# A mixture-of-experts kernel: routed tokens in one group of 111 tiles instead of two of 63, results kept by expert and gathered back by class

**Profile.** How to read it: one execution, slowest core, us unless ns; L and a number is a source line. 1 busy time by engine, 2 the same in 40 slices (tenths; PEclk the granted TensorE clock), 3 DMA queues, 4 the chain that set the end, 5 groups by cost and what they waited for, 6 DMA issues and landing times. The chain is left out here.

```text
span 3312.9 us, 60871 instructions
## 1 busy us (share of the span) xinstructions
PE 2917.5 (88%) x18186; PEld 2556.1 (77%) x18248; DVE 2044.5 (62%) x5416; ACT 1815.7 (55%) x4653; POOL 1550.9 (47%) x1910
## 2 busy tenths in 40 slices
PE   6999999987699908999999999599999999779991
PEld 4888888876699806887878888488888888668981
DVE  6555555557456637777777777555555555655663
ACT  4555555544466506676666676455555555446660
POOL 2535344442346666575565665223233232244675
PEclk9999999999999958999999999799999999989996
DMA  2202021112645530000000000000000000254563
GB/s 72 88 14 84 28 77 35 54 66 85 251 125 154 148 100 20 1 20 8 17 11 3 18 1 1 26 14 14 15 14 14 14 1 1 85 207 151 148 173 105
DMA packets 121610, 204.09 MB, mean 62 GB/s; under 512 B 22338, under 2 KB 94660, under 8 KB 114884
## 3 DMA queue, kind: packets, MB, share of 16 engines
q0 software_dynamic: 26752, 91.55, 9.1%
q1 hardware_dynamic: 58096, 75.23, 6.7%
q10 hardware_dynamic: 36436, 33.19, 3.0%
HBM read 140.13 MB, written 59.78 MB: 60 GB/s over the span
## 5 line engine op out<-in xcount | busy, mean ns | idle before, releaser
L556 POOL TENSOR_TENSOR f2at_e<-f2at_e,f2at_rden 128x512 f32<-128x512 f32 (+3 forms) x256 | 176.7, 722 | 477.8 <-DVE f2at_rden L998 477.8
L556 POOL TENSOR_TENSOR f1at_e<-f1at_e,f1at_rden 128x512 f32<-128x512 f32 (+3 forms) x256 | 176.6, 720 | 366.6 <-DVE f1at_rden L998 366.6
L556 POOL TENSOR_TENSOR aa_e<-aa_e,aa_rden 128x512 f32<-128x512 f32 (+3 forms) x256 | 212.6, 859 | 172.6 <-DVE aa_rden L1005 172.6
L829 ACT ACTIVATE f2at_e<-f2at_s_ps,f2at_nmax 128x512 f32<-128x512 f32 (+3 forms) x256 | 132.9, 526 | 126.9 <-DVE f2at_nmax L972 126.9
L829 ACT ACTIVATE f1at_e<-f1at_s_ps,f1at_nmax 128x512 f32<-128x512 f32 (+3 forms) x256 | 132.9, 525 | 126.2 <-DVE f1at_nmax L972 126.2
L989 DVE CUSTOM_DVE_ANT_0 aa_e<-aa_s_ps,block_mask 128x512 f32<-128x512 f32 (+3 forms) x256 | 115.5, 489 | 121.9 <-PE aa_s_ps L82 121.9
L1353 POOL DMA_INDIRECT f2m_zg<-zrows,f2m_rows x126 | 121.5, 964 | 119.7 <-DVE f2m_cw_tile L1838 93.0
L1353 POOL DMA_INDIRECT f1m_zg<-zrows,f1m_rows x126 | 120.6, 957 | 119.3 <-DVE f1m_cw_tile L1838 93.0
L972 DVE TENSOR_REDUCE f2at_nmax<-f2at_s_ps 128x1 f32<-128x512 f32 (+3 forms) x256 | 113.1, 483 | 100.7 <-PE f2at_s_ps L682 100.6
L972 DVE TENSOR_REDUCE f1at_nmax<-f1at_s_ps 128x1 f32<-128x512 f32 (+3 forms) x256 | 113.1, 483 | 100.3 <-PE f1at_s_ps L682 100.2
L1015 DVE TENSOR_TENSOR f2at_pt_lo<-f2at_t_ps,f2at_pt_hi 128x384 fp32r<-128x384 f32 (+1 forms) x192 | 103.7, 596 | 96.4 <-ACT f2at_pt_hi L847 96.4
(11 more groups left out here) (489 smaller groups left out, 12056.9 us busy)
## 6 DMA issues: line engine op xcount, KB each, us to landing
wsplit<-f1at_split_cut POOLq DMA_DIRECT2D x16, 1088.0 KB, 5.3
f1m_ws<-wsplit SPq DMA_DIRECT2D x16, 1088.0 KB, 10.1
f2m_ws<-wsplit SPq DMA_DIRECT2D x16, 1088.0 KB, 10.1
yrows<-f1m_yo ACTq DMA_DIRECT2D x126, 128.0 KB
yrows<-f2m_yo ACTq DMA_DIRECT2D x126, 128.0 KB
f1at_split_raw<-wraw_in POOLq DMA_DIRECT2D x18, 608.0 KB, 6.3
wshared<-f1at_split_cut POOLq DMA_DIRECT2D x2, 1088.0 KB, 5.0
f1m_sh<-wshared SPq DMA_DIRECT2D x1, 2176.0 KB, 8.2
```

Of the source, the lines that this page charges most:

```text
L556: last = pool.tensor_tensor(w, w, rden[:, n % 2, int(linear), i:i + 1].to_broadcast([P, WIDTH[i]]), ALU.mult)
L829: last = act.activation(e[:, buf, E_AT[i]:E_AT[i] + WIDTH[i]], s_ps[:, (SU * n + unit) % S_BANKS, start:start + WIDTH[i]], ACT.Exp, bias=n ...
```

**Old kernel.**

| | us |
|---|---|
| median of three executions | 3317.9 (3311.8 to 3320.23) |
| profiled execution | 3314.71 |
| its span | 3312.9 |
| TensorE busy | 2917.5 (88%) |
| VectorE busy | 2044.5 (62%) |
| ScalarE busy | 1815.7 (55%) |
| GpSimd busy | 1550.9 (47%) |

**Reference program.**

```python
def _L0_ffn_ref(hidden_states, ...):          # E, K, I = 16, 6, 176
    h = rmsnorm(x, ln1_w)
    ...                                       # causal softmax attention, 16 heads of 128
    x = x + ao
    t = rmsnorm(x, ln2_w).reshape(-1, d)
    probs = jax.nn.softmax(t @ gate_w.T, axis=-1)
    topv, topi = jax.lax.top_k(probs, K)
    topv = topv / jnp.sum(topv, axis=-1, keepdims=True)
    cw = zeros((T, E)).at[arange(T)[:, None], topi].add(topv)
    g = einsum('td,eid->eti', t, eg_w); u = einsum('td,eid->eti', t, eu_w)
    routed = einsum('eti,edi,te->td', silu(g) * u, ed_w, cw)
    shared = silu(t @ sg_w.T) * (t @ su_w.T) @ sd_w.T
    return x + (routed + shared).reshape(b, s, d)

x = x + 0.5 * _L0_ffn_ref(_layernorm(x), ...)   # x: (4, 512, 256)
x = x + _L0_attn_ref(_layernorm(x), ...)        # block softmax + linear attention
x = x + 0.5 * _L0_ffn_ref(_layernorm(x), ...)   # the same weights
```

**Change tried.** One group of tokens replaces the two halves: 111 tiles instead of 126. Each expert has a region of its own in yrows (16 tiles), into which its tiles are stored unscaled, copied out of PSUM by VectorE. A token's six results are gathered in six classes, by rising expert; class k starts when expert 10 + k is stored. The token's weight is applied as the row is added to x. The weights of 16 experts share ten places; the later ones wait for an earlier expert's tiles. TensorE reads two register values per tile instead of one, and ScalarE one for each store. The gather ring has 72 places instead of eight. The rows of yrows are cleared by 21 DMAs during the first attention. Separately, the hybrid attention takes its score groups in another order, and VectorE's feature steps are cut in parts.

```diff
-HALF_SLOTS = (HALF * P * TOPK + EXPERTS * (P - 1)) // P
-SLOT_TILES = 2 * HALF_SLOTS
+SLOT_TILES = (TOKENS * TOPK + EXPERTS * (P - 1)) // P
-ZG, AHEAD, YO, HOT, BACK = 8, 6, 4, 4, 8
-BACK_FROM, BACK_ADD = 74, 72
+CLEAR_TILES, CLEARS = 14, 21
+ZG, YO, HOT, LANDED = 56, 4, 4, 16
+W_SLOTS = 10
+RING = TILES + ZG
-RESIDENT_FIRST = 2
+RESIDENT_FIRST = 3
-S_UNITS = [[3], [2], [1, 0]]
+SOFTMAX_UNITS = [[3], [2], [1, 0]]
+LINEAR_UNITS = [[2], [3], [1, 0]]
...
+            def clear(at):
+                if side:
+                    rows = clear_tiles[bass.ds(at, CLEAR_TILES * P), :].rearrange("(n p) d -> p n d", p=P)
+                    sp.dma_start(rows, zero[:, :].unsqueeze(1).to_broadcast([P, CLEAR_TILES, D])).then_inc(tiles_cleared, 16)
...
-                features(g, 0, n + 1)      # linear_step
+                feature_sum(g, 0, n + 1)
                 turned_lo(g, n - 1)
+                q_features(g, n + 1)
                 local_max(g, n)
                 v_step(g, n, last)
-                features(g, 1, n + 1)
+                feature_sum(g, 1, n + 1)
+                k_features(g, n + 1)
                 invert_local(g, n)
+                k_features_lo(g, n + 1)
...
             for e in range(RESIDENT_FIRST, EXPERTS):
+                if e >= W_SLOTS:
+                    end = sp.value_load(tile_end[0:1, e - W_SLOTS:e - W_SLOTS + 1], min_val=1, max_val=SLOT_TILES + 1)
+                    sp.wait_ge(scaled, end)
                 fetch(e)
-                confirm(e - 2)
+                if e > RESIDENT_FIRST:
+                    confirm(e - 1)
...
+            def room(n):
+                if n >= RING:
+                    old = n - RING
+                    if old < SLOT_TILES:
+                        pool.wait_ge(x_turned, old + 1)
+                    else:
+                        pool.wait_ge(x_summed, old - SLOT_TILES + 1)
+                if n >= LANDED:
+                    pool.wait_ge(gathered[n % LANDED], 16 * (n // LANDED))
...
-                pool.tensor_tensor(hot_e[:, t % HOT, :, :], iota_tile.unsqueeze(1).to_broadcast([P, TOPK, HALF_SLOTS]),
+                pool.tensor_tensor(hot_e[:, t % HOT, :, :], iota_tile.unsqueeze(1).to_broadcast([P, TOPK, SLOT_TILES]),
...
-            pool.tensor_tensor(onehot[:, :, 1:EXPERTS], reached[:, :, 0:EXPERTS - 1], reached[:, :, 1:EXPERTS],
-                               ALU.subtract).then_inc(one_hots_done, 1)
-            for i in range(AHEAD, SLOT_TILES):
+            for i in range(TILES, SLOT_TILES):
                 gather(i)
-                if 0 <= i - BACK_FROM < HALF * TOPK:
-                    bring_back(i - BACK_FROM)
-            for c in range(HALF * TOPK, TILES * TOPK):
-                bring_back(c)
+            for k in range(TOPK):
+                e = EXPERTS - TOPK + k
+                end = pool.value_load(tile_end[0:1, e:e + 1], min_val=1, max_val=SLOT_TILES + 1)
+                pool.wait_ge(stored_tiles, end)
+                pool.tensor_tensor(one[:, :], one[:, :], one[:, :], ALU.mult).then_inc(returning, 1)
+                pool.wait_ge(returning, k + 1)
+                for c in range(TILES * k, TILES * k + TILES):
+                    bring_back(c)
...
-            for i in range(SLOT_TILES + 2):      # TensorE
+            for i in range(SLOT_TILES + 3):
+                if i < SLOT_TILES:
+                    e1 = pe.value_load(expert1[0:1, i:i + 1], min_val=1, max_val=EXPERTS)
+                    where[i] = pe.value_load(w_slot[0:1, 0, i:i + 1], min_val=0, max_val=W_SLOTS - 1)
+                if 0 <= i - 2 < SLOT_TILES:
+                    turn_h(i - 2)
                 turn_z(i + 1)
-                where[i] = up(i)
-                turn_h(i - 1)
-                down(i - 2, where.pop(i - 2))
+                up(i, e1, where[i])
+                down(i - 3, where.pop(i - 3))
...
             def store_out(i):
-                s, n = divmod(i, HALF_SLOTS)
-                act.wait_ge(scaled, i + 1)
-                act.dma_start(yrows[s][1 + P * n:1 + P * n + P, :], yo[:, i % YO, :]).then_inc(y_out[i % YO], 16)
+                tile = act.value_load(y_tile[0:1, i:i + 1], min_val=0, max_val=Y_TILES - 1)
+                act.wait_ge(scaled, i + 2)
+                act.dma_start(y_place(tile), yo[:, i % YO, :]).then_inc(y_out[i % YO], 16)
+
+            def confirm_store(i):
+                act.wait_ge(y_out[i % YO], 16 * (i // YO + 1))
+                act.sem_inc(stored_tiles, 1)
...
-            def scale_out(i):                    # ScalarE
-                act.activation(yo[:, i % YO, :], bank[:, R_Y[i % 2], 0:D], ACT.Copy,
-                               scale=cw_tile[:, i % ZG:i % ZG + 1]).then_inc(scaled, 1)
+            def copy_out(i):                     # VectorE
+                dve.tensor_copy(yo[:, i % YO, :], bank[:, R_Y[i % 2], 0:D]).then_inc(scaled, 1)
...
             def add_back(c):
-                t, j = divmod(c, TOPK)
-                dve.tensor_tensor(x[:, t, :], x[:, t, :], y[:, c % BACK, :], ALU.add).then_inc(x_summed, 1)
+                k, t = divmod(c, TILES)
+                j = TOPK - 1 - k
+                landed(dve, SLOT_TILES + c)
+                dve.scalar_tensor_tensor(out=x[:, t, :], in0=ring(SLOT_TILES + c), scalar=cw_of[:, t, j:j + 1], in1=x[:, t, :],
+                                         op0=ALU.mult, op1=ALU.add).then_inc(x_summed, 1)
...
-            for i in range(SLOT_TILES + 1):      # VectorE
-                ...
-                if 0 <= i - BACK_ADD < HALF * TOPK:
-                    add_back(i - BACK_ADD)
-            for c in range(HALF * TOPK, TILES * TOPK):
+            for i in range(SLOT_TILES + 4):
+                h_low(i - 2)
+                z_low(i + 1)
+                copy_out(i - 4)
+                sort_returns(i - 4)
+                gate_up(i)
+            for c in range(RETURNS):
                 add_back(c)
```

More of the change, by code:

```diff
@@ L412, in attention_phase @@
     ident, ident_bf, causal_bf, local_bf, block_mask, bo = consts
+    S_UNITS = LINEAR_UNITS if linear else SOFTMAX_UNITS
     (wqk_hi, wqk_lo, wv_hi, wv_lo, wo_hi, wo_lo, phi_sc), (w_loads, phi_load, w_views) = weights
@@ L510, in _ @@
                     load(0, piece, count)
+                    clear(CLEAR_TILES * P * n)
+                    n += 1
             with sp.Fori(1, GROUPS) as g:
-                for piece, count in LOADS:
+                for k, (piece, count) in enumerate(LOADS):
                     load(g, piece, count)
+                    clear(g * (CLEAR_TILES * P * NP) + CLEAR_TILES * P * (n + k - NP))
+            if side:
+                sp.wait_ge(tiles_cleared, 16 * CLEARS)
         def split_piece(split, g, n, last):
@@ L883, in step @@
                     act.sem_inc(proj_hi, 1)
+                if projects and linear:
+                    q_features_hi(g, n + 1)
                 if SPLIT_STEP.get(n) == "v":
@@ L1200, in moe_phase @@
             ("ms", "rms_std", "rrms", "squares", "rowmax", "rowsum", "rsum", "topsum", "rtop"))
[L1201 to L1205, removed]
+        tiles_i = sb("tiles_i", [P, 2, EXPERTS], I32)
+        tiles_n = sb("tiles_n", [P, EXPERTS])
+        cum = sb("cum", [P, 5, EXPERTS + 8])
+        base1 = sb("base1", [P, EXPERTS])
+        reached = sb("reached", [P, EXPERTS])
+        table = sb("table", [P, 2])
         expert1 = sb("expert1", [1, SLOT_TILES], I32)
+        y_tile = sb("y_tile", [1, SLOT_TILES], I32)
+        tile_end = sb("tile_end", [1, EXPERTS], I32)
+        w_slot = sb("w_slot", [1, 2, SLOT_TILES], I32)
+        w_slot_f = sb("w_slot_f", [1, 2, SLOT_TILES])
         rows = sb("rows", [P, SLOT_TILES], I32)
-        onehot = sb("onehot", [P, SLOT_TILES, EXPERTS])
-        zg = sb("zg", [P, ZG, ZROW])
+        slot1, cw, y_slot1, y_shift = (sb(name, [P, TILES, EXPERTS]) for name in ("slot1", "cw", "y_slot1", "y_shift"))
+        shift = sb("shift", [P, EXPERTS])
+        y_slot8 = sb("y_slot8", [P, TILES, 8])
+        y_row = sb("y_row", [P, TILES, TOPK], I32)
+        same = sb("same", [P, TPS, TOPK, EXPERTS])
+        cw_of = sb("cw_of", [P, TILES, TOPK])
         zT_hi, zT_lo = (sb(f"zT_{s}", [P, 2, KT * P], F32R) for s in ("hi", "lo"))
@@ L1239, in moe_phase @@
         lT = over("lT", [2 * EXPERTS, 2, SEQ])
-        logits, left1, shifted, ex, sel, cw, slot1 = (
-            over(name, [P, TILES, EXPERTS]) for name in ("logits", "left1", "shifted", "ex", "sel", "cw", "slot1"))
+        logits, left1, shifted, ex, sel = (
+            over(name, [P, TILES, EXPERTS]) for name in ("logits", "left1", "shifted", "ex", "sel"))
         mask = over("mask", [P, TILES * EXPERTS], BF16)
@@ L1250, in moe_phase @@
         hot_a = over("hot_a", [P, HOT, TOPK, P], F16)
[L1251 to L1254, removed]
+        hot_e = over("hot_e", [P, HOT, TOPK, SLOT_TILES])
+        hot_b = over("hot_b", [P, HOT, TOPK, SLOT_TILES], F16)
+        pad_part = over("pad_part", [P, SLOT_TILES])
```

(135 more changed lines are left out.)

259 lines of the change are left out of this document (128 added, 131 removed).

**Estimate beforehand.** It took TensorE to bound the routed expert stages at 2.22 us per tile. About -60 us per stage, twice -120, with -10 in linear attention and +2 for clearing, gave 3190 us, range 3148 to 3245.

**Outcome.** Run time went up by 0.63%.

The kernel became slower: 3336.94 us (3331.99 to 3341.8) against 3317.9 us, a ratio of 1.0063 with a 95% interval of 1.0046 to 1.0079. The span of the profiled execution is 3335.4 us against 3312.9 us, 22.5 us more.

A forecast was written before the change was run, and what follows sets the result against it.

The forecast's parts named there:

- The pace: Routed expert loops: TensorE-bound at 2.22 us per tile; 126 tiles become 111, saving 33 us per stage.
- small gains at both ends: Routed loops: token rows fetched before gathers back save 6 us late; seven weight loads first, not fourteen, save 8 us at the start.
- the strongest way to the other side: Routed loops: second register load per tile stalls TensorE's queue, pace 2.22 to 2.8 us, costing 133 us: 3325 us.
- the rival: Routed loops: the second register load stalls TensorE, 3325 us; chance of any slower outcome 0.03.
- The tail: First gather to last add: 62 us before, about 45 us after, with gathers at 1.26 us; gain 16 us.
- Routing: Routing stage: hot_e from 378 to 666 columns, GpSimd 1.16 to about 2.0 us; net +3 us.
- The hybrid attention: Linear attention: TensorE waits 36.0 us for VectorE's denominators; the new order may give back 10 us.
- The clearing of the result rows: First attention: adds DMA that should stay hidden; +2 us.

**Why the prediction was wrong.**

**The main cause is the second register load that TensorE makes for each tile.** The change lets experts share ten weight places, so TensorE reads the place as well as the expert. With two loads a tile takes 2.76 us, in the new order of the step and in the old. With one it takes 2.08 us in the new order and 2.33 in the old, and with none 2.01 in the new. With the expert of each tile written in as a constant, which takes out one of the two loads, the changed kernel took 3222.96 us, 114 us less than its 3336.94 and clearly faster than before; with one load added to the old kernel that took 3427.76 us, 114 us more than beside it. Where the loads stand does not matter: moved together to another place 3339.7 us, set apart 3335.59 us.

- *The pace.* The prediction let the old 2.22 us per tile stand for the 111 tiles, which with small gains at both ends made each loop 47 us shorter. This is the step that failed. TensorE's products did become fewer (63.5 us less busy), but a tile with two loads takes 2.76 us, so each loop became 11 to 13 us longer. The prediction named this as the strongest way to the other side, with a pace of 2.8 us and 3325 us (its own terms, 3190 + 133, give 3323). But it gave only 0.06 to all outcomes that are not clearly faster, and no reason for setting the rival aside. The old kernel's one load left TensorE busy for 49.86 of 50 us; that shows that one load fitted, and not that a second would.
- *The tail.* The prediction expected it 16 us shorter per phase, with gathers and adds side by side at the full pace of the gathers. This step failed too: the tail became 2.6 us shorter in the first phase and 1.5 us longer in the second. While VectorE adds rows that have landed, with two SBUF operands and no gap, one gather by GpSimd takes 24.64 us in the first phase and 26.22 in the second, instead of 0.96, and those behind it start late. With the second operand read from PSUM, in the last phase alone, every gather took 0.96 us and that tail 48.6 instead of 75.0 us.
- *The two together.* With one load taken out the changed kernel took 3222.96 us, 33 us above the 3190 forecast, and even that nearness is in part luck: the loops were 62 us shorter than before, more than the 47 forecast, and the tails 14 and 16 us longer, where 16 less was forecast.
- *Routing.* Forecast +3 us per phase, measured +5.6 and +15.4. GpSimd's step for the wider lists takes 1.48 us per token tile, less than the 2.0 expected, but the pairs of token tiles came every 6.4 us or later instead of every 5.34. This stage scatters: over the changed kernel and the six programs made from it the first routing took 117.5 to 120.2 us and the second 117.9 to 123.3, over the old kernel and the one made from it 107.9 to 112.0. So the true size is some 10 us per phase, and the gap between the two phases is mostly scatter.
- *The hybrid attention.* The direction was right and the size too small: 23.9 us shorter, where 10 were forecast. With the old order put back alone the time rose to 3354.56 us. The wait that the prediction went by, for VectorE's denominators, did fall by about 10, from 36.0 to 25.1 us; one that it did not name, ahead of the product with the values, fell from 40.7 to 3.6.
- *The clearing of the result rows* fits the forecast of +2 us: the first attention took 3.8 us more. No run took the clearing out alone.

**What to carry to other kernels.**

An engine's datapath can be the bound, and so can the stream of instructions that feeds it. A register read that leaves no trace of idle time may still have used the last slack, as the one load per tile did here, so before adding one per tile, add a useless one to the old kernel and look at the pace. Adds that are saved up for the end are not free either: run together, with two SBUF operands each, they held up one of the very gathers that the last of them need, for some 25 us. And a releaser in the waits is inferred: where the engine named was done long ago by the code's own counts, look for instructions that the trace leaves out.

**What the runs showed of the hardware that was not expected.**

Two register loads per tile gave the same pace of 2.76 to 2.78 us, over the whole loop, in four programs: the changed kernel, the loads moved, the loads apart, and the kernel before with a second load, which has another order of products. One load left TensorE busy for 50.00 of 50 us. So the cost does not grow evenly: in device time it is 17 us for the first load together with the addresses that it feeds, and 114 us for the second. And adds that follow each other without a gap, with two SBUF operands, held one indirect gather of GpSimd for 18 to 27 us in each routed phase of the changed kernel and of the programs made from it; where one operand lay in PSUM, none was held.
